# Two graph-attention layers and the projection between them as one stage, their rows kept on chip

### Which function is being tuned?

```python
def gat_conv(x, src, dst, W, att_src, att_dst, bias, heads, out_ch):
    h = (x @ W).reshape(N, heads, out_ch)
    a_src = jnp.einsum('nhc,hc->nh', h, att_src)
    a_dst = jnp.einsum('nhc,hc->nh', h, att_dst)
    e = jax.nn.leaky_relu(a_src[src] + a_dst[dst], NEG_SLOPE)
    m = jax.ops.segment_max(e, dst, num_segments=N)
    ex = jnp.exp(e - m[dst])
    s = jax.ops.segment_sum(ex, dst, num_segments=N)
    alpha = ex / (s[dst] + 1e-16)
    out = jax.ops.segment_sum(h[src] * alpha[:, :, None], dst, num_segments=N)
    return out.reshape(N, heads * out_ch) + bias

h = relu(gat_conv(x, src, dst, W1, att_src1, att_dst1, b1, 8, 128))
g = log_softmax(gat_conv(h, src, dst, W2, att_src2, att_dst2, b2, 8, 64))
x = layernorm(x + g)          # then two edge-attention layers
out = layernorm(x + layers(x))
```

### Which lines change?

GAT1, the projection and GAT2 become one stage without a barrier inside, written out as 160 units instead of loops over heads. GAT1's rows stay in SBUF, are transposed from there, and bias and ReLU are applied by ScalarE on the way out of PSUM; W2 is loaded and split into high and low parts during GAT1's last head. GAT2's logits are weighed on VectorE; those of head 0 are spread over the partitions by a matmul with a row of ones, the other heads' as before by a broadcast load. Buffers of probabilities become 4 (transposed ones 3) instead of 5. In the front, GAT1's logits are made for all nodes at once, turned (heads on partitions), by float32 matmuls after the sixth group of counts; the projection starts at step 10 instead of 5 and has four parts a tile instead of five; and the broadcast loads of the first two heads are issued at the front's end. In the last stage the closing scaling moves from VectorE to ScalarE, and the load of the gain goes first.

```diff
-    STEPS = max(G, START + PARTS * T + 4)
+    DST = 32
+    LOWER = 2
+    WEIGH = 4
+    LOGITS = 6
+    START = 10
+    PARTS = 4
+    STEPS = max(G, START + PARTS * T + 2)
...
+        h = gat.h1
+        offset_hot = gat.at("offset_hot", [P, RING, W], BF16, gat.PAIR)
+        w_high = gat.at("w1_high", [128, K, M], F32R, gat.ROWS)
...
+                if s == LOGITS + len(spans) + 1:
+                    sp.wait_ge(logits_saved, len(spans))
+                    for i, rows in enumerate((a_t[0:H], a_low_t[:])):
+                        sp.dma_start(a_src_rows[i], rows).then_inc(a_stored, 16)
+                t, at = s // per_tile, s % per_tile
+                if at == 3 and t >= 2:
+                    store_diag(t - 2)
+            sp.wait_ge(group_done, G)
+            sp.wait_ge(a_stored, 32)
+            for head in range(2):
+                for i in range(2):
+                    sp.dma_start(gat.pair[:, head, i], a_src_rows[i, head:head + 1, :].to_broadcast([P, N])).then_inc(a_spread, 16)
+            for t in range(T - 2, T):
+                store_diag(t)
+            sp.wait_ge(a_spread, 64)
             for i in range(2):
...
+            def save_logits(j):
+                a, width = spans[j]
+                if j == 0:
+                    act.wait_ge(w_low_done, K)
+                act.wait_ge(logits_summed, j + 1)
+                act.copy(a_t[0:H, a:a + width], logits_bank(j)[0:H])
+                act.activation(a_low_t[:, a:a + width], logits_bank(j)[0:H], ACT.Copy, scale=NEG_SLOPE)
...
+            def logits(j):
+                if j == 0:
+                    pe.wait_ge(wa_saved, 1)
+                    pe.wait_ge(x_loaded[0], 16)
+                    pe.wait_ge(x_loaded[1], 16)
+                a, width = spans[j]
+                for c in range(K):
+                    total = pe.matmul(logits_bank(j), wa[:, c], x_sb[:, c, a:a + width], start=c == 0, stop=c == K - 1)
+                total.then_inc(logits_summed, 1)
+
+            def turn_dst():
+                pe.wait_ge(ident_made, 1)
+                pe.wait_ge(logits_saved, len(spans))
+                for t in range(T):
+                    block_t = pe.transpose(dst_bank[:, t * H:(t + 1) * H], a_t[DST:DST + H, t * P:(t + 1) * P],
+                                           k.ident[DST:DST + H, DST:DST + H])
+                block_t.then_inc(dst_turned, 1)
 
...
-            def project_atts(t):
-                slot = t % 2
-                if t == 0:
-                    pe.wait_ge(wa_low_done, 1)
-                if t >= 1:
-                    pe.wait_ge(a_rows_saved, t)
-                terms = ((x_high, wa_high), (x_high, wa_low), (x_low, wa_high))
-                for c in range(K):
-                    for i, (x, v) in enumerate(terms):
-                        total = pe.matmul(a_bank, x[:, slot, c], v[:, c], start=c == 0 and i == 0, stop=c == K - 1 and i == 2)
-                total.then_inc(a_summed, 1)
-
...
+class GatBuffers:
+
+
+    def __init__(self, k, ctx, hidden):
+        nc, P, T, N, D, H = k.nc, k.P, k.T, k.N, k.D, k.H
+        self.nc, self.hidden = nc, hidden
+        self.gap1 = ctx.enter_context(nc.sbuf_tensor("a_dst_gap1", [P, T, H], F32))
+        self.HALF = T * BANK * 4
+        sizes = (2 * self.HALF, 2 * self.HALF, self.padded(16 * N))
+        places = [nc.sbuf_base + (-nc.sbuf_base) % 32]
+        for size in sizes:
+            places.append(places[-1] + size)
+        ctx.enter_context(nc.sbuf_tensor("gat_room", [128, sum(sizes) // 4], F32))
+        self.HIDDEN, self.ROWS, self.PAIR = places[:3]
+        self.h1 = self.at("h1", [128, 2, T, BANK], F32, self.HIDDEN)
+        self.rows = self.at("rows1", [P, T, hidden], F32, self.ROWS)
+        self.pair = self.at("a_pair", [P, 2, 2, N], F32, self.PAIR)
+        self.y = self.at("x_rows_sb", [P, T, D], F32, self.ROWS)
...
+def stage_gat(k, gat, w2, bias1, atts, bias2, x, a_src_rows, log_rows, turned_w):
+
+
+    nc, P, T, N, D, H = k.nc, k.P, k.T, k.N, k.D, k.H
+    LAYERS = 2
+    PER = H * T
+    UNITS = LAYERS * PER
+    PROBS, KEPT = 4, 3
+    HALF = BANK // 2
+    K = w2.shape[0] // 128
+    FREE_HEADS = 4
+    CUT_AT = 56
+    TAIL = 2 * T // 5
+    spans = ((0, TAIL * P), (TAIL * P, 2 * TAIL * P), (2 * TAIL * P, N))
...
+            def load_pair(layer, head):
+                for i in range(2):
+                    sp.dma_start(gat.pair[:, head % 2, i], a_src_rows[i, head:head + 1, :].to_broadcast([P, N])
+                                 ).then_inc(a_loaded[head % 2], 16)
 
...
-                for half in range(2):
-                    sp.wait_ge(stored[half], 16 * H)
-            if loads:
-                sp.wait_ge(prefetched, 16 * len(loads))
-            if log_rows is not None:
-                sp.wait_ge(logs_stored, 16 * (3 * T - 2))
+            sp.dma_start(bias_cols[:], bias1.rearrange("(c p) -> p c", p=128), allow_slow_non_contiguous=True
+                         ).then_inc(bias_loaded, 16)
+            for i, v in enumerate(atts):
+                sp.dma_start(att_rows[:, i], v.rearrange("(o h) c -> o (h c)", o=1).to_broadcast([P, D])).then_inc(att_loaded, 16)
+            for head in range(H):
+                if head == FREE_HEADS:
+                    sp.wait_ge(summed, FREE_HEADS * T)
+                    for c in range(K // 2):
+                        sp.dma_start(w_rows[:, 2 * c:2 * c + 2], w2[c * 256:(c + 1) * 256, :].rearrange("(c p) o -> p c o", p=128)
+                                     ).then_inc(w_loaded[c], 16)
+                if head + 2 < H:
+                    sp.wait_ge(ramp_done, (head + 1) * T)
+                    load_pair(0, head + 2)
+                for t in range(3 * head, min(3 * head + 3, T)):
+                    store_logs(t)
+            sp.wait_ge(x_turned, T)
+            sp.wait_ge(a_saved, T)
+            for i, rows in enumerate((a_src_t, a_low_t)):
+                sp.dma_start(a_src_rows[i], rows[:]).then_inc(a_stored, 16)
+            sp.wait_ge(a_stored, 32)
+            load_pair(1, 1)
+            sp.dma_start(gat.bias_rows[:], bias2.rearrange("(o c) -> o c", o=1).to_broadcast([P, D])).then_inc(rows_loaded, 16)
+            sp.dma_start(gat.y[:], x.rearrange("(t p) d -> p t d", p=P)).then_inc(rows_loaded, 16)
+            for head in range(H - 2):
+                sp.wait_ge(ramp_done, PER + (head + 1) * T)
+                load_pair(1, head + 2)
+            sp.wait_ge(rows_loaded, 32)
+            sp.wait_ge(logs_stored, 16 * (2 * T - 2))
+
...
+            def turn_rows(t):
+                pe.wait_ge(final_done, PER - T + t + 1)
+                if t == 0:
+                    pe.wait_ge(probs_saved, PER - 1)
+                elif t == 1:
+                    pe.wait_ge(probs_saved, PER)
+                else:
+                    pe.wait_ge(y_done, t - 1)
+                for c in range(K):
+                    block_t = pe.transpose(x_bank(t, c), gat.rows[:, t, c * 128:(c + 1) * 128], k.ident[0:P, 0:P])
+                block_t.then_inc(x_turned, 1)
+
+            def project(t):
+                if t == 0:
+                    pe.wait_ge(w_low_done, K)
+                pe.wait_ge(x_low_done, t + 1)
+                if t >= 2:
+                    pe.wait_ge(h_saved, t - 1)
+                for c in range(K):
+                    for i, (v, w) in enumerate(((x_high[t % 2], w_high), (x_high[t % 2], w_low), (x_low[t % 2], w_high))):
+                        total = pe.matmul(h_bank(t), v[:, c], w[:, c], start=c == 0 and i == 0, stop=c == K - 1 and i == 2)
+                total.then_inc(h_summed, 1)
...
+            def spread(j):
+                a, b = spans[j]
+                pe.wait_ge(a_saved, b // P)
+                pe.wait_ge(y_done, T - 1 if j < 2 else T)
+                pe.matmul(spread_bank(j), k.ones_row[:], a_src_t[0:1, a:b], start=True, stop=True).then_inc(src_spread, 1)
+
+            for n in range(PER - 1):
+                turn(n)
+                if n >= 2:
+                    weigh(n - 2)
+            turn(PER - 1)
+            weigh(PER - 3)
+            turn_rows(0)
+            weigh(PER - 2)
+            turn_rows(1)
+            weigh(PER - 1)
+            for t in range(T):
+                project(t)
+                if t + 2 < T:
+                    turn_rows(t + 2)
+                if t >= 1:
+                    turn_src(t - 1)
+                if t == T - 2:
+                    spread(0)
+                    spread(1)
+            turn_src(T - 1)
+            spread(2)
+            for n in range(PER, UNITS + 2):
+                if n < UNITS:
+                    turn(n)
+                if n >= PER + 2:
...
+            def cut_w(c):
+                if c % 2 == 0:
+                    act.wait_ge(w_loaded[c // 2], 16)
+                act.copy(w_high[:, c], w_rows[:, c]).then_inc(w_high_done, 1)
+
+            def bend(t):
+                act.wait_ge(x_turned, t + 1)
+                if t == 0:
+                    act.wait_ge(bias_loaded, 16)
```

(189 more changed lines are left out.)

555 lines of the change are left out of this document (193 added, 362 removed).

### What did one profiled run look like?

How to read it: one execution, slowest core, us unless ns; L and a number is a source line. 1 busy time by engine, 2 the same in 40 slices (tenths; PEclk the granted TensorE clock), 3 DMA queues, 4 the chain that set the end, 5 groups by cost and what they waited for, 6 DMA issues and landing times. The chain is left out here.

```text
span 1918.9 us, 36271 instructions
## 1 busy us (share of the span) xinstructions
PE 1641.2 (86%) x14216; PEld 1533.6 (80%) x14216; DVE 1306.3 (68%) x2316; ACT 1135.3 (59%) x2002; POOL 124.2 (6%) x106
## 2 busy tenths in 40 slices
PE   5997699998494999993697999998779799999861
PEld 5896699998374999993695888888769688888861
DVE  5885899995246999975325777775642577777567
ACT  1454688886223888884435777774243577777330
POOL 0000000000360000002000000000200000000020
PEclk7999899999696999996798999999889899999985
DMA  4111122210412101001586432102048643310203
GB/s 161 44 46 39 67 96 95 96 67 22 126 46 103 64 26 52 26 1 36 141 209 131 118 81 72 54 2 55 1 130 215 135 108 81 77 43 1 55 1 112
DMA packets 82458, 145.64 MB, mean 76 GB/s; under 512 B 13302, under 2 KB 52318, under 8 KB 81038
## 3 DMA queue, kind: packets, MB, share of 16 engines
q1 hardware_dynamic: 82318, 143.73, 26.2%
HBM read 95.21 MB, written 37.13 MB: 69 GB/s over the span
## 5 line engine op out<-in xcount | busy, mean ns | idle before, releaser
L1119 PE MATMUL banks<-h_gat,probs_t_gat 125*125 (+2 forms) x3200 | 373.8, 273 | 0.0
L1119 PEld LDWEIGHTS banks<-h_gat,probs_t_gat 125*125 125x125 f32 x3200 | 364.7, 190 | 0.0
L1661 DVE CUSTOM_DVE_ANT_0 probs_att<-banks,logs_or_y 125x1250 f32<-125x1250 f32 x160 | 233.6, 1460 | 157.8 <-PE banks L1573 157.8
L1074 DVE SCALAR_TENSOR_TENSOR probs_gat<-a_src_pair_gat,a_dst_gap_gat,a_low_pair_gat 125x1250 f32<-125x1250 f32 x160 | 240.3, 1503 | 24.1 <-DMA a_low_pair_gat<-a_src_rows 24.1
L1629 ACT COPY probs_t_att<-banks 125x375 f32<-125x375 f32 (+1 forms) x480 | 205.2, 532 | 83.3 <-PE banks L1583 83.2
L1111 PE MATMUL banks<-ident,probs_gat 125*125 125x125 f32 x1600 | 211.1, 280 | 49.3 <-ACT probs_gat L1041 49.3
L1621 ACT ACTIVATE probs_att<-probs_att,neg_max_att 125x1250 f32<-125x1250 f32 x160 | 218.4, 1365 | 48.9 <-DVE neg_max_att L1661 48.9
L1079 DVE CUSTOM_DVE_ANT_0 probs_gat<-probs_gat,log_counts 125x1250 f32<-125x1250 f32 x160 | 233.6, 1460 | 0.0
L1111 PEld LDWEIGHTS banks<-ident,probs_gat 125*125 125x125 f32 x1600 | 192.8, 193 | 50.6 <-ACT probs_gat L1041 50.6
L1041 ACT ACTIVATE probs_gat<-probs_gat,neg_max_gat 125x1250 f32<-125x1250 f32 x160 | 212.8, 1330 | 33.2 <-DVE neg_max_gat L1079 32.7
L1048 ACT COPY probs_t_gat<-banks 125x1250 f32<-125x1250 f32 x160 | 190.1, 1188 | 2.1 <-PE banks L1111 2.1
(11 more groups left out here) (210 smaller groups left out, 2607.2 us busy)
## 6 DMA issues: line engine op xcount, KB each, us to landing
logs_or_y<-log_rows SPq DMA_DIRECT2D x20, 610.4 KB
q_first<-q_rows SPq DMA_DIRECT2D x12, 1000.0 KB, 16.9
q_rows<-q_out_qkv SPq DMA_DIRECT2D x40, 250.0 KB
a_src_pair_gat<-a_src_rows SPq DMA_DIRECT2D x16, 610.4 KB
a_low_pair_gat<-a_src_rows SPq DMA_DIRECT2D x16, 610.4 KB
q_att<-q_rows SPq DMA_DIRECT2D x8, 1000.0 KB, 17.5
log_counts<-counts_fr SPq DMA_DIRECT2D x50, 122.1 KB
gat_rows<-final_gat SPq DMA_DIRECT2D x16, 312.5 KB
```

Of the source, the lines that this page charges most:

```text
L1074: dve.scalar_tensor_tensor(probs[:, n.tile % B], a_src[:, n.parity], a_dst_gap[:, n.tile, bass.ds(n.head, 1)], a_low[:, n.parity], ALU.add ...
L1119: total = pe.matmul(out_bank(n.tile), probs_t[:, n.tile % B, i], h_sb[:, i, bass.ds(n.head * CH, CH)], start=i == 0, stop=i == T - 1)
L1661: dve.tensor_tensor_reduce(probs[:, u % SLOTS], scores, logs[:, t % KEPT], -1.0, -FLOOR, ALU.add, ALU.min, neg_max[:, column(u)]).then_inc ...
```

### What were the times without the change?

| what | value |
|---|---|
| time, median of 3 runs | 1922.1 us (1912.01 to 1922.59) |
| profiled execution | 1920.97 us, span 1918.9 us |
| TensorE matmul busy | 1641.2 us, 86% of the span |
| VectorE busy | 1306.3 us, 68% |
| ScalarE busy | 1135.3 us, 59% |
| GpSimd busy | 124.2 us, 6% |
| granted TensorE clock, mean | 0.920 of full speed |

### What was expected?

The prediction took TensorE to bound the attentions, busy 20.00 of 20 us in steady state. Its terms, 47 - 3 + 5 + 4 = 53 us, led from 1922 to 1868 us, range 1844 to 1894.

### Did it help?

Run time went down by 2.7%.

| | before | after |
|---|---|---|
| median of 4 runs | 1922.3 us (1912.0 to 1923.5) | 1865.7 us (1859.7 to 1874.2) |
| profiled execution, span | 1920.97, 1918.9 us | 1874.17, 1872.4 us |
| TensorE matmul busy | 1641.2 us, 86% | 1643.6 us, 88% |
| GpSimd busy | 124.2 us | 76.9 us |
| granted TensorE clock, mean | 0.920 | 0.928 |

The ratio of after to before is 0.9734, 95% interval 0.9702 to 0.9767: 1868 was forecast, 1865.7 came. TensorE does as much as before (2.4 us more); what left the span is its idle time. The profiled execution of after is the longest of its four, so the spans differ by 46.5 us where the medians differ by 56.7.

A forecast was written before the change was run, and what follows sets the result against it.

The forecast's parts named there:

- The attention units cost what they cost now: In both attentions: unrolling changes none of TensorE's work, so the 160 units, one every 3.28 us, cost the same.
- The rival: In the unrolled attentions: TensorE's instructions arrive late, 160 units lose 0.5 us each, 80 us, about 1950 us; slower 0.03.
- The handover from GAT1 to GAT2 falls from 122.6 to 75 us: Between GAT1's last output and GAT2's logits: 66 us of projection, 2 to start, 7 after; a gain of 47 us.
- The 2 us allowed for the start: Start of the projection after GAT1: estimated at 2 us, as rows and weights are already in SBUF.
- the tail: After the projection's last tile, before GAT2's logits: copy, weighing, transpose and spread by matmul, 7 us.
- Cutting W2 during GAT1 gives back 3 us: In GAT1: cutting W2 there takes VectorE's small slack and may return 3 us of the gain.
- The front's end gains 5 us: Before GAT1's first logits: 12.49 us broadcast wait, now issued earlier; new logits matmuls cost about the old; gain 5 us.
- The last stage gains 4 us: In the last stage: two scalings, 1.00 us a pair, leave VectorE, five times; gain 4 us.

### Why was the prediction right?

The forecast was 1868 us, and the kernel took 1865.7. The gain is the waits around the projection between the two attentions, which the change took out by keeping GAT1's rows on chip, cutting W2 during GAT1 and spreading head 0's logits by matmul. With these three put back behind GAT1 in the otherwise changed kernel, still one unrolled stage without barriers, it took 1901.7 us against 1862.0 for the changed kernel and 1914.1 for the kernel before on one chip: 39.7 of the 52.1 us were gone again. In the profiles 33.2 us of this lie between GAT1's first and GAT2's first logits, where the three act; the rest lies in later code that did not differ.

Step by step:

- *The attention units cost what they cost now* held. A unit takes 3.27 us after, 3.28 before, with TensorE busy throughout. GAT2's eighty units took 277.7 us after and 277.5 before. The rival, late instructions in the unrolled code at 0.5 us a unit, did not come.
- *The handover from GAT1 to GAT2 falls from 122.6 to 75 us* held: 122.3 to 71.8, a gain of 50.5 where 47 was forecast. The tile period stayed 6.55 us, as forecast. The 2 us allowed for the start were not needed (the first product runs before GAT1's last copy), and the tail took 5.0 instead of 7. Taken back one at a time, the spread matmuls cost 9.3 us of the stretch, the early W2 13.0, the rows on chip 17.7: 40 in sum, and 32 when all three were taken back. The waits for rows and W2 overlap: the first product came 17.7 us after GAT1's last copy with the rows put back, 10.5 with W2, and 24.0 with all three.
- *Cutting W2 during GAT1 gives back 3 us* was too small for what GAT1 lost, 5.7 us. The trace splits this into 1.6 us where VectorE is full with the cutting (12 units in 40.87 instead of 39.28 us), 2 us for the first two row transposes, which now run inside GAT1's end, and about 2 us more at half clock at GAT1's start. There TensorE had stood idle for 32.8 us instead of 25.1; that this delayed the clock is not shown. The first was named in the prediction, the other two were not.
- *The front's end gains 5 us* came out at 3.2 in the profile of after, and at 3.1 to 6.5 over the six profiles with the same front, against one of before. So its size may well have been right, but not for the reason given, the earlier issue of the loads: from the front's other work to the first logits VectorE now has 18.3 us where it had 14.5. The prediction was right that the front cannot end before the broadcast has landed. It missed that four tiles have to land now, 2.5 MB, where GAT1's first logits waited for two, and that the rest of the front would be shorter: it had put the new logits matmuls at what the old ones cost, but TensorE's last front matmul started at 170.45 instead of 181.35 us and VectorE's front work ended 7.0 us sooner. Of these 7.0 us 3.8 were lost in the wait. With head 0's two tiles alone broadcast there, VectorE waited 8.75 us instead of 18.31, and the kernel took 1858.0 us, 0.967 of before instead of 0.973. So by the trace the change leaves some 10 us on the table.
- *The last stage gains 4 us* was too large: 3.3 from its start to the end of the last scaling, of which 1.7 were lost again in a longer final store, so 1.6.
- Not forecast: 2.8 us more in the closing stage and the two layers, whose code did not change. A second profile of the changed kernel does not show them (996.5 us from the closing stage's to the last stage's start, 997.0 before); they are spread between runs, not an effect of the change.

That the forecast came within 2.3 us is partly luck. Its four terms sum to 53 us; in the profile of after they measure 50.5 - 5.7 + 3.2 + 1.6 = 49.6, the handover above its forecast and the others below. And the spans of the changed kernel's two profiles, 1872.4 and 1859.6 us, lie 12.8 us apart.

Open: about 14 of the 46 us that the stretch from GAT1's first to GAT2's first logits lost are not in the three parts (394.3 us before, 380.3 with the three put back). The traces of these two kernels put 12.5 us of them ahead of the projection, whose first product came 36.5 us after GAT1's last copy, against 24.0. It waited for the second tile of rows, and that tile's load was issued 9.4 us later after the copy: 1.3 us for the stage change, 3.9 because W2 was loaded in eight pieces instead of four, 4.2 for the attention weights' loads queued ahead. GpSimd's addition of the bias to that tile is another 2.3. From the first product to GAT2's first logits it was 3.6 us longer in the kernel before, and GAT1 itself 2.3 us shorter. So removing the barriers is worth little by itself here, though that is read from the traces; no run undid one of these alone.

### What carries over to other kernels?

Before fusing stages, follow the path from the last output of one to the first bounded work of the next and price each wait on it: here the steady 3.27 us a unit could not move, while 122 us of handover held 66 us of work. Parts taken out together overlap, so their single prices (40 us) sum to more than they cost jointly (32). And a load issued earlier gains less when more bytes have to land before the next stage may start: four broadcasts where two were waited for gave back 3.8 of the 7.0 us that the front had won.

### What did the runs show of the hardware?

**Loads to 125 partitions kept the DMA engines busy for a third of their time.** Busy table of the changed kernel at the front's end, while the logits' broadcast loads run and nothing computes, and of the same kernel with W2 loaded only behind GAT1, in the 2 us of that load with the highest rate (DMA share of 16 engines and GB/s are the last two columns):

```profile
184.00:189.00 5.00, 0.00 (x0) 0.00 (x0) 0.00 (x0) 0.00 (x0) 0.00 (x0) 0.50 0.32 132
```

```profile
476.00:478.00 2.00, 0.00 (x0) 0.00 (x0) 0.11 (x1) 0.76 (x2) 0.00 (x0) 0.59 1.14 340
```

The broadcast to 125 partitions moved 132 GB/s at a share of 0.32; the load of W2 to 128 partitions 340 GB/s at a share of 1.14, that is with all engines busy, and 210 to 340 over its 8 us. That it is not the broadcasting shows the plain reload of GAT1's rows to 125 partitions: 131 to 135 GB/s at 0.32 to 0.33 (478 to 503 us, in the kernel with the rows put through DRAM). The Trainium skill, "DMA: Bandwidth & Descriptors", section "Why a DMA increments its semaphore by 16 and not by 1", says that a DMA is split over the largest number of engines up to 16 that divides the slowest dimension of both sides. For 125 that is 5 of 16, a share of 0.31, and the trace agrees with its 0.32; no run here moved these loads with another number of partitions.

**The clock's rise at GAT2's start moved between runs of the same code.** Busy table of the changed kernel's first profile over 20 us, then of its second over 10 us, each from 5 us behind GAT2's first logits on (the clock is the third column from the end):

```profile
552.00:557.00 5.00, 3.66 (x15) 3.37 (x16) 5.00 (x6) 3.46 (x5) 0.00 (x0) 0.50 0.32 123
557.00:562.00 5.00, 4.59 (x23) 4.30 (x22) 5.00 (x11) 4.39 (x6) 0.00 (x0) 0.50 0.29 108
562.00:567.00 5.00, 5.00 (x25) 5.00 (x25) 4.04 (x8) 2.27 (x4) 0.00 (x0) 0.50 0.34 127
567.00:572.00 5.00, 5.00 (x41) 5.00 (x39) 3.56 (x6) 2.87 (x5) 0.00 (x0) 0.82 0.33 128
```

```profile
547.00:552.00 5.00, 3.29 (x14) 3.00 (x15) 5.00 (x6) 3.62 (x5) 0.00 (x0) 0.50 0.32 121
552.00:557.00 5.00, 3.94 (x35) 3.75 (x35) 5.00 (x11) 4.22 (x7) 0.00 (x0) 0.98 0.34 110
```

Both start at half clock (0.50, that is 1.2 GHz) after TensorE stood idle for 6.6 us. In the second the clock is nearly all of 2.4 GHz (0.98) in the next stretch, in the first only partly so (0.82) in the fourth. GAT2 took 277.7 us in the first and 272.8 in the second; over all the kernels here it took 272.8 to 283.0. The longest, with GAT1's rows through DRAM, was also the one whose clock rose last: it stood at 0.50 until 591 us, 30 us behind GAT2's first logits. So up to 10 us of a single profile's span hang on this, and differences of that size are read from the medians. The Trainium skill, "TensorE: Matmul & The Clock Gate", Part 1, likewise calls the point of the rise variable from run to run, but puts the variation at half a microsecond; here it moved from the second 5 us stretch to the fourth in the same code, and the measurement decides. It also puts the penalty under 1% of a typical span; 10 of 1872 us is 0.5%, which agrees.
